# Two graph convolutions whose eight relation products lie in two PSUM banks per column, with the queries moved to the next pass

## The chip, the cores and the metric

The kernel runs on one core of a Trainium2 chip as one program. The metric is the device time of one execution in microseconds (us). Engines that matter here: TensorE (PE: matmuls and transposes, results in PSUM), VectorE (DVE), ScalarE (ACT), GpSimd (POOL: elementwise work, and the issue of indirect DMAs, the gathers) and SyncE (SP: plain DMAs). Each runs its own instructions strictly in the order in which they were written, and waits on semaphores that the others raise.

## What is computed

Fifty thousand nodes with 128 features pass through four graph layers. The change is in the first (two relational convolutions) and at the start of the second (attention over edges). Cut from the reference:

```
def rgcn(x, src, dst, edge_attr, W, root, bias, num_nodes):
    msg = zeros((E, f))
    for r in range(8):
        hr = x @ W[r]
        msg = msg + hr[src] * edge_attr[:, r][:, None]
    agg = segment_sum(msg, dst, num_segments=num_nodes)
    return agg + x @ root + bias

out = gelu(layer_norm(x, ln1_g, ln1_b));   out = rgcn(out, ..., W1, root1, b1)
out = gelu(layer_norm(out, ln2_g, ln2_b)); out = rgcn(out, ..., W2, root2, b2)
...
Q = x @ Wq + bq;  K = x @ Wk + bk;  V = x @ Wv + bv
attn = sum(Q[dst] * K[src], axis=-1) * scale + edge_bias[edge_type]
```

So an edge's message is the source row times each of eight 128 x 128 matrices, each product scaled by the edge's own factor for that relation, all eight added.

## The kernel before

Edges are sorted by target beforehand, and lie as 128 partitions x 400 columns. A **batch** is four columns (512 edges), and each pass runs over 100 batches. The program is a chain of passes (classes and functions below) with a barrier after each; the two convolutions and the pass of the scores follow each other, from 1,709 to 4,906 us of the profile.

`batches(turns, (stage, lag), ...)` writes out an engine's order: in iteration i it emits, in the order of its arguments, each stage for batch i - lag. What stands first in the argument list stands first in each iteration on that engine, and there is no other scheduler.

A convolution's batch goes through these steps. POOL gathers the source rows (L352). PE transposes them (`turn`, L1034), ACT applies the gelu (`transposed`, L1067) into `rows_t`. PE multiplies by the eight matrices, two columns at a time: relations 0 and 1 into `scaled_ps` (L1046), relations 2 to 7 into three banks `y_ps` (L1058), two relations x two columns a bank. ACT scales relation 0 into `starts` and relation 1 into `aside` (`scaled`, L1079). DVE adds the scaled relations 2 to 7 one after the other on top of `starts`, 24 instructions a batch (`add_relations`, L1101). POOL adds `aside` (L1026). DVE then keeps the running sums over the columns (`add_up`, L338), adds the node's own product `root_ps` (`conv`, L1181), takes the norm's statistics (`stats`, L214), and makes the norm's `shift` (L254) from the scale that POOL has rooted (L242); ACT applies the norm (`apply`, L261). PE's own path is `own.turn` (L1151), ACT's gelu (`own_t`, L1158), `own.product` (bias L314, matmuls L321).

The second convolution also adds the old row (`new`, L1442), transposes the normed row (`turn_h`, L1367), and makes queries, keys and values in one 384 wide product a column (`head`, L314 and L1381), which ACT copies out (`evacuate`, L1414) and SP stores to two tables. `Root` is told how many banks `root_ps` has: two in the first convolution, one in the second. So `own.product` of a batch waits for `conv` of two batches earlier in the first, and of the batch before in the second.

The lags matter. DVE's iteration b holds `add_up` and `conv` of batch b-3, `add_relations` of batch b, `stats` of b-3, `shift` of b-4. ACT's iteration b+1 holds `apply` of b-5, then `transposed` of b+1, then `scaled` of batch b. PE's iteration b+1 holds the products of batch b and, in the second convolution, `own.product` of b-2 and `own.turn` of b.

The scores' pass loads the queries from the table, ACT zeroes all but those at a segment's end, DVE spreads them back over the segment, and multiplies them with the keys that POOL gathers (L1489).

## Time and profile before

| what | us |
|---|---|
| median of three runs (9130.03 to 9134.44) | 9131.01 |
| the profiled execution | 9139.67 |
| its span in the trace | 9137.9 |
| first convolution, first to last relation product | 1724.5 to 2793.0 |
| second convolution, first to last relation product | 2848.7 to 4278.9 |
| scores, first to last gather | 4384.7 to 4902.3 |

Over the whole span DVE is busy 73%, PE 67%, POOL 57%, ACT 41%. These shares are means over stages with different limits, so each stage is read by itself below: the busy time of each engine within it, then one batch in order of time, and who waits for whom. A row of the order of time is: start, duration, engine, line, operation, output<-inputs, shapes, how many in a row, and in brackets the engine's idle time before it and who ended that. PEclk is the granted TensorE clock (1.00 is 2.4 GHz, 0.50 is 1.2 GHz).

### The profile page before, as it was taken

Reading aid. Unit: us, or ns where it says so; the run is one execution under the profiler, and the core shown is the slowest. Engines: PE = TensorE matmul, PEld = TensorE weight load, DVE = VectorE, ACT = ScalarE, POOL = GpSimd, SP = SyncE. Lnnn points to the kernel's source line nnn. Section 1 sums busy time; section 2 is a strip of 40 time slices with the busy share of each in tenths; the row PEclk is TensorE's granted clock in tenths of the full one; section 3 lists DMA queues with packets and bytes.
Section 4 is the critical chain, followed back from the end, with each engine's and each line's share of the span. In section 5 each row is a group of like instructions: output and inputs, shape, how many; then the busy total and the mean of one; then the engine's idle time right before and its main releaser. Section 6 shows DMA issues by size and latency. Waiting matters only on the chain. (4 is left out here: it accounts for less than half of the span.)

```text
span 9137.9 us, 111803 instructions
## 1 busy us (share of the span) xinstructions
PE 6157.9 (67%) x25210; PEld 3832.4 (42%) x25210; DVE 6659.7 (73%) x24434; ACT 3717.1 (41%) x9243; POOL 5218.1 (57%) x5059
## 2 busy tenths in 40 slices
PE   4455555488887999999000666666999899966400
PEld 1222222377775666665000455453555444434200
DVE  9988888599997777776466777775666699977500
ACT  0133433244443555554221455554555455544300
POOL 0188888455554545542673666665444466657677
PEclk9877777799998999998555777777999999978755
DMA  0133333433332444444563444444666466667533
GB/s 11 33 110 109 111 109 108 72 99 100 99 98 94 163 160 166 166 162 149 175 202 102 129 132 135 134 130 137 193 190 192 153 209 210 209 200 252 194 105 103
DMA packets 1095132, 1280.37 MB, mean 140 GB/s; under 512 B 274430, under 2 KB 690620, under 8 KB 1094348
## 3 DMA queue, kind: packets, MB, share of 16 engines
q1 hardware_dynamic: 965484, 992.88, 33.9%
q0 software_dynamic: 128992, 280.35, 10.5%
q8 instruction: 216, 3.54, 0.2%
q14 instruction: 440, 3.60, 0.1%
HBM read 600.33 MB, written 672.43 MB: 139 GB/s over the span
## 5 line engine op out<-in xcount | busy, mean ns | idle before, releaser
L352 POOL DMA_INDIRECT unit_a_rows<-h,src_of_edge x400 | 388.3, 971 | 467.2 <-DVE unit_a_sums L338 368.1
L1101 DVE SCALAR_TENSOR_TENSOR second_messages<-second_y_ps,record,second_messages 128x128 f32<-128x128 f32 x2000 | 551.2, 343 | 98.5 <-PE second_y_ps L1058 98.4
L850 PE MATMUL sort_at_ps<-sort_free,sort_hi_t 128*128 128x400 f32 x800 | 489.9, 705 | 163.9 <-DVE sort_place L778 163.9
L1058 PE MATMUL second_y_ps<-second_weights,second_rows_t 128*128 128x256 f32 x2400 | 585.1, 381 | 0.0
L1058 PE MATMUL first_y_ps<-first_weights,first_rows_t 128*128 128x256 f32 x2400 | 559.5, 383 | 0.4 <-DVE first_messages L1101 0.4
L1101 DVE SCALAR_TENSOR_TENSOR first_messages<-first_y_ps,record,first_messages 128x128 f32<-128x128 f32 x2000 | 533.9, 342 | 0.6 <-DVE first_messages L1101 0.4
L1058 PEld LDWEIGHTS second_y_ps<-second_weights,second_rows_t 128*128 128x128 f32 x2400 | 450.7, 191 | 77.5
L1058 PEld LDWEIGHTS first_y_ps<-first_weights,first_rows_t 128*128 128x128 f32 x2400 | 448.3, 190 | 79.6 <-DVE first_messages L1101 21.4
L1026 POOL TENSOR_TENSOR second_messages<-second_messages,second_aside 128x512 f32<-128x512 f32 x100 | 153.7, 1537 | 559.8 <-DVE second_messages L1101 559.1
L352 POOL DMA_INDIRECT unit_b_rows<-unit,src_of_edge x400 | 405.3, 1013 | 115.4 <-issue 114.5
L352 POOL DMA_INDIRECT evolved_rows<-scaled,src_of_edge x400 | 398.9, 997 | 122.0 <-issue 113.8
L1489 POOL DMA_INDIRECT scores_kv<-keys_values,src_of_edge x400 | 397.1, 993 | 121.9 <-issue 110.3
L473 POOL DMA_INDIRECT embedded<-sort_out,slot_of_node x400 | 392.7, 982 | 110.2 <-issue 109.3
L864 POOL DMA_INDIRECT records<-sort_row,sort_place_i x400 | 384.6, 962 | 121.7 <-issue 121.1
L352 POOL DMA_INDIRECT by_number_rows<-by_slot,slot_of_node x400 | 378.3, 946 | 132.0 <-issue 120.1
L352 POOL DMA_INDIRECT second_rows<-z,src_of_edge x400 | 388.0, 970 | 114.6 <-issue 114.2
L352 POOL DMA_INDIRECT first_rows<-z_by_node,src_of_edge x400 | 386.6, 966 | 114.8 <-issue 114.6
L1414 ACT COPY second_qkv<-second_qkv_ps 128x384 f32<-128x384 f32 x401 | 192.6, 480 | 614.5 <-PE second_qkv_ps L1381 614.5
L261 ACT ACTIVATE sort_h<-sort_rows,sort_first_shift,sort_first_scale 128x128 f32<-128x128 f32 x400 | 164.8, 482 | 665.8 <-DVE sort_first_shift L254 665.8
L1601 PE MATMUL softmax_tails_ps<-softmax_diag,ones 128*128 128x512 f32 x8 | 7.3, 1066 | 565.4 <-DVE softmax_diag L1637 560.4
L1381 PE MATMUL second_qkv_ps<-second_w_qkv,second_h_t 128*128 128x384 f32 x802 | 382.7, 560 | 0.0
L261 ACT ACTIVATE first_out<-first_conv,first_norm_shift,first_norm_scale 128x128 f32<-128x128 f32 x401 | 165.2, 482 | 486.1 <-DVE first_norm_shift L254 486.1
(506 smaller groups left out, 19620.7 us busy)
## 6 DMA issues: line engine op xcount, KB each, us to landing
x_h<-second_x_h SPq DMA_DIRECT2D x100, 512.0 KB, 4.2
keys_values<-second_qkv SPq DMA_DIRECT2D x100, 512.0 KB, 5.6
sums_wide<-unit_a_sums SPq DMA_DIRECT2D x100, 384.0 KB, 2.4
z_by_node<-sort_out SPq DMA_DIRECT2D x100, 258.0 KB, 3.8
sort_rows<-in_x SPq DMA_DIRECT2D x100, 256.0 KB, 3.0
first_own<-embedded SPq DMA_DIRECT2D x100, 256.0 KB, 3.7
sums_a<-first_sums SPq DMA_DIRECT2D x100, 256.0 KB
z<-first_out SPq DMA_DIRECT2D x100, 256.0 KB, 2.5
```

Source lines behind the costliest of these rows:

```text
L261: last = act.activation(out[:, j, :], rows[:, j, :], function, bias=self.shift[at.s][:, j:j + 1], scale=self.scale[at.s][:, j:j + 1])
L352: pool.indirect_dma_start(out=slots[at.s][:, j, 0:width], out_offset=None, in_=table[:, :], in_offset=bass.IndirectOffsetOnAxis(ap=numbers ...
L473: pool.indirect_dma_start(out=by_slot[:, :], out_offset=bass.IndirectOffsetOnAxis(ap=g.pos[:, column:column + 1], axis=0), in_=out[at.s][: ...
L850: pe.matmul(at_ps[j % 2][:, :], hi_t[at.s][:, j, :], free[j % 2][:, :], start=True, stop=False)
L864: pool.indirect_dma_start(out=records[:, :], out_offset=bass.IndirectOffsetOnAxis(ap=place_i[at.s][:, j:j + 1], axis=0), in_=row[at.s][:, ...
L1026: pool.tensor_tensor(message, message, self.aside[at.s][:, :, :], ALU.add).then_inc(*self.pool_m.did("message"))
L1058: last = pe.matmul(self.y_ps[h][:, k, :, :], self.rows_t[at.s][:, c + k, :], self.weights[:, a:b, :], start=True, stop=True, skip_group_ch ...
L1101: dve.scalar_tensor_tensor(message, self.y_ps[h][:, k, rel - a, :], at.field(self.g, j, rel), so_far, ALU.mult, ALU.add).then_inc(*self.dv ...
L1381: pe.matmul(qkv_ps[:, :], h_t[at.s][:, j, :], wide[:, :], start=False, stop=True, skip_group_check=True).then_inc(*pe_q.did(f"qkv{j}"))
L1414: act.copy(qkv[at.s][:, j, :], qkv_ps[:, :]).then_inc(*act_q.did(f"qkv{j}"))
L1489: pool.indirect_dma_start(out=kv[at.s][:, j, :], out_offset=None, in_=kv_table[:, :], in_offset=bass.IndirectOffsetOnAxis(ap=g.src[:, colu ...
L1601: pe.matmul(tails_ps[k][half][:, :, :], g.ones[:, :], diag[k][:, heads, :], start=True, stop=True).then_inc(spread, 1)
```

## The change

Four edits. **One:** a column's eight products now come from two matmuls of 512 columns: relations 0 to 3 into `low_ps[k]`, 4 to 7 into `high_ps[k]`, one bank each, k being the column's place in its pair. ACT scales relations 0, 1 and 2 (`starts` and two `aside`s, 12 instructions a batch in place of 8), column by column; DVE adds relations 3 to 7 (20 instructions in place of 24) and waits, for each column's first, for all three of ACT's; POOL adds two `aside`s (two instructions in place of one). **Two:** `add_relations` is split in halves by the pair of columns, and the orders on DVE and PE are rewritten. **Three:** the second convolution makes keys and values alone, two columns per bank (256 wide each). **Four:** the scores' pass loads the normed rows (the second half of each `x_h` row), transposes them, makes the queries, and scales them from PSUM; the table of queries and its stores are gone.

```diff
 class Relations:
-    GROUPS = ((2, 4), (4, 6), (6, 8))
+    HALF = RELATIONS // 2
+    ORDER = (3, 4, 5, 6, 7)
...
+    def free_since(self, pe, at, c, part):
+        if c >= 2:
+            pe.wait_ge(*self.dve_m.after(at, f"part{c - 2}_{part}"))
+        elif at.has(1):
+            pe.wait_ge(*self.dve_m.after(at.back(1), f"part{c + 2}_{part}"))
...
+    def low(self, pe, at, c):
+        pe.wait_ge(*self.act_t.after(at, "rows_t"))
         for k in range(2):
+            self.free_since(pe, at, c + k, self.HALF - 1)
+            pe.matmul(self.low_ps[k][:, :, :], self.rows_t[at.s][:, c + k, :], self.weights[:, 0:self.HALF, :],
+                      start=True, stop=True).then_inc(*self.pe_y.did(f"low{c + k}"))
...
+    def high(self, pe, at, c):
         for k in range(2):
+            self.free_since(pe, at, c + k, RELATIONS - 1)
+            pe.matmul(self.high_ps[k][:, :, :], self.rows_t[at.s][:, c + k, :], self.weights[:, self.HALF:RELATIONS, :],
+                      start=True, stop=True).then_inc(*self.pe_y.did(f"high{c + k}"))
...
+        for k in range(2):
+            act.wait_ge(*self.pe_y.after(at, f"low{c + k}"))
+            act.activation(self.starts[at.s][:, c + k, :], self.low_ps[k][:, 0, :], ACT.Copy,
+                           scale=at.field(self.g, c + k, 0)).then_inc(*self.act_r.did(f"start{c + k}"))
+            for r in (1, 2):
+                last = act.activation(self.aside[r - 1][at.s][:, c + k, :], self.low_ps[k][:, r, :], ACT.Copy,
                                       scale=at.field(self.g, c + k, r))
+            last.then_inc(*self.act_r.did(f"aside{c + k}"))
...
-        pool.tensor_tensor(message, message, self.aside[at.s][:, :, :], ALU.add).then_inc(*self.pool_m.did("message"))
+        pool.tensor_tensor(message, message, self.aside[0][at.s][:, :, :], ALU.add).then_inc(*self.pool_m.did("second"))
+        pool.wait_ge(*self.pool_m.after(at, "second"))
+        pool.tensor_tensor(message, message, self.aside[1][at.s][:, :, :], ALU.add).then_inc(*self.pool_m.did("third"))
...
 def second_convolution  # PE, then DVE
-                batches(g.turns, (tails, 3, 1), (lambda at: r.turn(pe, at), 0), p00, h0,
-                        (lambda at: own.product(pe, at), 3, 1), p01, h1, (turn_own, 1, 1), p20, h2, p21, h3, (turn_h, 7, 1))
+                batches(g.turns, (tails, 3, 1), (lambda at: r.turn(pe, at), 0), (lambda at: r.low(pe, at, 0), 1),
+                        (lambda at: heads(at, 0), 8, 1), (lambda at: r.high(pe, at, 0), 1),
+                        (lambda at: own.product(pe, at), 3, 1), (turn_own, 1, 1), (lambda at: r.low(pe, at, 2), 1),
+                        (lambda at: heads(at, 2), 8, 1), (lambda at: r.high(pe, at, 2), 1), (turn_h, 7, 1))
...
-                batches(g.turns, (lambda at: r.add_up(dve, at), 3), (conv, 3, 1),
-                        (lambda at: r.add_relations(dve, at), 0), (new, 3, 1), (stats, 3, 1),
+                batches(g.turns, (lambda at: r.add_relations(dve, at, 0), 0), (lambda at: r.add_up(dve, at), 3), (conv, 3, 1),
+                        (lambda at: r.add_relations(dve, at, 2), 0), (new, 3, 1), (stats, 3, 1),
...
 def edge_scores  # PE and ACT, new
+                def turn(at):
+                    pe.wait_ge(*got_h.after(at))
+                    transpose_rows(pe, g, at, h_ps[at.s % 2], h[at.s]).then_inc(*pe_h.did("h_ps"))
+                def queries(at):
+                    pe.wait_ge(*act_h.after(at, "h_t"))
+                    rows_times(pe, at, q_ps[at.s % 2], h_t[at.s], weight[:, :], q_bias).then_inc(*pe_q.did("q_ps"))
...
+                batches(turns, (turn, 0), (queries, 1))
...
+                batches(turns, (copy, 0), (ends, 1))
```

The waits of `add_up`, `conv`, `apply`, `own.product` and `own.turn` are unchanged, and so is ACT's order of stages in the first convolution.

VectorE in the first convolution, one iteration between two makings of the norm's shift, before (`first_messages` are the edges' messages, `first_sums` the running sums, `first_conv` the sums with the node's own product):

```order
L254 SCALAR_TENSOR_TENSOR first_norm_shift<-first_norm_moments,first_norm_scale 128x4
L221 BN_AGGR first_norm_moments<-first_norm_stats 128x2 x4
L228 TENSOR_SCALAR first_norm_variance<-first_norm_moments 128x4
L338 SCALAR_TENSOR_TENSOR first_sums<-first_sums,record,first_messages 128x128 x4
L1181 SCALAR_TENSOR_TENSOR first_conv<-first_sums,record,first_root_ps 128x128 x4
L1101 SCALAR_TENSOR_TENSOR first_messages<-first_y_ps,record,first_starts 128x128 x2
L1101 SCALAR_TENSOR_TENSOR first_messages<-first_y_ps,record,first_messages 128x128 x10
```

The same stretch of VectorE in the changed kernel:

```order
L254 SCALAR_TENSOR_TENSOR first_norm_shift<-first_norm_moments,first_norm_scale 128x4
L221 BN_AGGR first_norm_moments<-first_norm_stats 128x2 x4
L228 TENSOR_SCALAR first_norm_variance<-first_norm_moments 128x4
L1110 SCALAR_TENSOR_TENSOR first_messages<-first_low_ps,record,first_starts 128x128 x2
L1110 SCALAR_TENSOR_TENSOR first_messages<-first_high_ps,record,first_messages 128x128 x8
L338 SCALAR_TENSOR_TENSOR first_sums<-first_sums,record,first_messages 128x128 x4
L1189 SCALAR_TENSOR_TENSOR first_conv<-first_sums,record,first_root_ps 128x128 x4
```

The running sums and the addition of the own product stood between the shift and the first relation of the next batch; they now stand behind the first pair's relations.

TensorE in the second convolution, one iteration before, from the transposes of the gathered rows on (`second_root_ps` is the own product, `second_x_ps` the transposed own rows):

```order
L1034 MATMUL second_t_ps<-ident,second_rows 128x128 x4
L1046 MATMUL second_scaled_ps<-second_weights,second_rows_t 128x256 x2
L1058 MATMUL second_y_ps<-second_weights,second_rows_t 128x256 x4
L314 MATMUL second_qkv_ps<-second_b_qkv_parts,second_b_qkv_ones 128x384
L1381 MATMUL second_qkv_ps<-second_w_qkv,second_h_t 128x384
L314 MATMUL second_root_ps<-second_bias_parts,second_bias_ones 128x512
L321 MATMUL second_root_ps<-second_root,second_own_t 128x128 x4
L1058 MATMUL second_y_ps<-second_weights,second_rows_t 128x256 x2
L314 MATMUL second_qkv_ps<-second_b_qkv_parts,second_b_qkv_ones 128x384
L1381 MATMUL second_qkv_ps<-second_w_qkv,second_h_t 128x384
L1151 MATMUL second_x_ps<-ident,second_own 128x128 x4
L1046 MATMUL second_scaled_ps<-second_weights,second_rows_t 128x256 x2
```

The same stretch of TensorE in the changed kernel (`second_kv_ps` are the keys and values):

```order
L1039 MATMUL second_t_ps<-ident,second_rows 128x128 x4
L1055 MATMUL second_low_ps<-second_weights,second_rows_t 128x512 x2
L314 MATMUL second_kv_ps<-second_b_kv_parts,second_b_kv_ones 128x512
L1389 MATMUL second_kv_ps<-second_w_kv,second_h_t 128x256 x2
L1062 MATMUL second_high_ps<-second_weights,second_rows_t 128x512 x2
L314 MATMUL second_root_ps<-second_bias_parts,second_bias_ones 128x512
L321 MATMUL second_root_ps<-second_root,second_own_t 128x128 x4
L1159 MATMUL second_x_ps<-ident,second_own 128x128 x4
L1055 MATMUL second_low_ps<-second_weights,second_rows_t 128x512 x2
```

On TensorE the own product keeps its place ahead of the second pair's products; on VectorE the `conv` that it waits for has moved behind the first pair's relations.

## Rows read from the trace of the kernel before

**Rows 1.** Busy us (instructions) by engine, clock, DMA: inside first, inside second convolution

```profile
1900.00:2700.00 800.00, 704.39 (x3635) 574.80 (x3634) 784.05 (x3117) 388.04 (x1111) 458.49 (x445) 1.00 0.33 98
3000.00:4200.00 1200.00, 1166.63 (x5377) 806.02 (x5376) 922.45 (x3564) 625.23 (x1571) 592.88 (x510) 1.00 0.49 164
```

**Rows 2.** Who waited for whom, whole span: us in total, times, longest

```profile
ACT first_out L261 <- DVE first_norm_shift L254: 486.1, 101, 5.8
...
PE second_root_ps L314 <- DVE second_conv L1181: 55.0, 98, 4.4
```

**Rows 3.** Order of time, one batch of the first convolution

```profile
2299.13 1.27 POOL L1026 TENSOR_TENSOR first_messages<-first_messages,first_aside 128x512 f32<-128x512 f32 x1 [2.84 <-DVE first_messages L1101]
2299.68 0.74 DVE L254 SCALAR_TENSOR_TENSOR first_norm_shift<-first_norm_moments,first_norm_scale 128x4 f32<-128x4 f32 x1
...
2300.51 1.65 ACT L261 ACTIVATE first_out<-first_conv,first_norm_shift,first_norm_scale 128x128 f32<-128x128 f32 x4 [4.92 <-DVE first_norm_shift L254]
...
2300.85 1.51 DVE L338 SCALAR_TENSOR_TENSOR first_sums<-first_sums,record,first_messages 128x128 f32<-128x128 f32 x4
...
2302.82 0.61 ACT L1079 ACTIVATE first_starts<-first_scaled_ps,record 128x128 f32<-128x128 f32 x2
...
2303.51 0.60 DVE L1101 SCALAR_TENSOR_TENSOR first_messages<-first_y_ps,record,first_starts 128x128 f32<-128x128 f32 x2
...
2306.62 0.60 DVE L1101 SCALAR_TENSOR_TENSOR first_messages<-first_y_ps,record,first_starts 128x128 f32<-128x128 f32 x2
...
2309.72 0.86 DVE L214 BATCH_NORM_STATS2 first_norm_stats<-first_conv 128x6 f32<-128x128 f32 x4
...
2310.50 0.73 DVE L254 SCALAR_TENSOR_TENSOR first_norm_shift<-first_norm_moments,first_norm_scale 128x4 f32<-128x4 f32 x1
```

**Rows 4.** Order of time, one batch of the second convolution

```profile
3501.11 0.60 ACT L1079 ACTIVATE second_starts<-second_scaled_ps,record 128x128 f32<-128x128 f32 x2
...
3501.90 0.37 PE L314 MATMUL second_root_ps<-second_bias_parts,second_bias_ones 3*128 3x512 bf16 x1 [0.36 <-DVE second_conv L1181]
...
3503.19 1.03 PE L1058 MATMUL second_y_ps<-second_weights,second_rows_t 128*128 128x256 f32 x4
...
3505.17 0.60 PE L1151 MATMUL second_x_ps<-ident,second_own 128*128 128x128 f32 x4
...
3505.60 1.03 PE L1046 MATMUL second_scaled_ps<-second_weights,second_rows_t 128*128 128x256 f32 x4
...
3506.47 1.89 PE L1058 MATMUL second_y_ps<-second_weights,second_rows_t 128*128 128x256 f32 x8
3506.67 0.63 ACT L1079 ACTIVATE second_starts<-second_scaled_ps,record 128x128 f32<-128x128 f32 x2
...
3508.29 0.33 PE L314 MATMUL second_qkv_ps<-second_b_qkv_parts,second_b_qkv_ones 3*128 3x384 bf16 x1
...
3511.41 0.68 DVE L1442 TENSOR_TENSOR second_x_h<-second_conv,second_old 128x512 f32<-128x512 f32 x1
...
3512.91 0.33 DVE L254 SCALAR_TENSOR_TENSOR second_norm_shift<-second_norm_moments,second_norm_scale 128x4 f32<-128x4 f32 x1
...
3515.57 0.61 ACT L1079 ACTIVATE second_starts<-second_scaled_ps,record 128x128 f32<-128x128 f32 x2
```

**Rows 5.** Order of time in the later attention pass: DVE beside consecutive GpSimd operations

```profile
5502.97 1.05 DVE L254 SCALAR_TENSOR_TENSOR attend_norm_x_shift<-attend_norm_x_moments,attend_norm_x_scale 128x4 f32<-128x4 f32 x1 [3.11 <-POOL attend_norm_x_scale L242]
```

**Rows 6.** The same stretch, GpSimd alone

```profile
5502.91 1.09 POOL L1753 TENSOR_TENSOR attend_messages<-attend_v,attention 128x512 f32<-128x512 f32 x1
5503.96 1.27 POOL L1767 TENSOR_TENSOR attend_h_in<-attend_h_in,attend_bo 128x512 f32<-128x512 f32 x1
```

**Rows 7.** Busy us by engine and clock around a PE gap in the sorting pass

```profile
1004.20:1008.00 3.80, 0.00 (x0) 0.00 (x0) 3.48 (x18) 1.55 (x7) 2.89 (x4) 0.85 0.46 149
1008.00:1013.20 5.20, 4.92 (x13) 2.33 (x13) 3.28 (x15) 0.12 (x1) 4.38 (x6) 0.50 0.09 29
```

**Rows 8.** The scores' gathers, from the page's costliest groups

```profile
L1489 POOL DMA_INDIRECT scores_kv<-keys_values,src_of_edge x400 | 397.1, 993 | 121.9 <-issue 110.3
```

More of the change, by code:

```diff
@@ L1388, in _ @@
[L1388 to L1392 removed]
+                        pe.wait_ge(*act_q.after(at.back(1), "kv2"))
```

253 lines of the change are left out of this document (129 added, 124 removed).

## Prediction

> **What bounds the kernel now.** I read the busy time by stage first, then one batch of each convolution in order of time. In the first convolution VectorE is busy 784 of 800 us and TensorE 704, in the second TensorE 1,167 of 1,200 and VectorE 922; the granted clock is 1.00 in both [rows 1]. So the first is VectorE's, the second TensorE's, and a batch takes 2311.23 - 2300.42 = 10.81 us in the first (from one shift's end to the next, [rows 3]) and 3515.57 - 3501.11 = 14.46 us in the second (between ScalarE's scalings, [rows 4]). What the reader should see next is not a busy share but a distance: in [rows 3] VectorE's shift ends at 2300.42, ScalarE, which has waited 4.92 us for it, starts to apply the norm at 2300.51, and only behind that and the next gelu does it scale the next batch's relations, at 2302.82. VectorE needs these at 2303.51. Between, VectorE had the sums and `conv` to do, from 2300.85 to 2303.51: 2.66 us of work that fills ScalarE's detour almost exactly.
>
> **First convolution, engine work.** VectorE adds 20 relations in place of 24. Twelve take 2306.62 - 2303.51 = 3.11 us [rows 3], 0.26 each, so 4 x 0.26 = 1.04 us a batch would be saved if VectorE stayed the bound. ScalarE gets four more scalings of 0.26 (0.61 for two that overlap), beside VectorE. TensorE's eight matmuls of 512 columns have no row; I price one as four records of 256, 0.87 (3505.60 to 3506.47) to 0.91 us (3506.47 to 3508.29, eight of them) [rows 4], and take 0.91, that is no saving.
>
> **First convolution, the loop.** The order moves the sums and `conv` behind the first pair's relations, ScalarE's order stays. In VectorE's iteration b the first thing is now the first pair of batch b. Its scalings are in ScalarE's iteration b+1, behind `apply` of b-5, which waits for the shift made at the end of VectorE's iteration b-1. So from one shift's end, 0:
> - ScalarE starts scaling at 2302.82 - 2300.42 = 2.40. A column is three scalings, 2 x 0.26 + 0.36 = 0.88; VectorE starts 0.08 later (before: 2303.51 after 2303.43): 3.36. Since only moments and variance are left to do (over by 0.43, the sums' start in [rows 3]), it waits 2.9 us.
> - The pair's other column waits for its own three: 0.78 later, 4.14. Nine more instructions: 6.48.
> - Sums and `conv`, 2.66: 9.14. The second pair, ten by 0.26: 11.74; its products and scalings are made during 3.4 to 9.
> - From the last relation to the shift's end, 2311.23 - 2309.72 = 1.51: **13.25**.
>
> That is 2.44 more a batch. The loop needs a shift five batches earlier, so 95 batches: +232; the first five keep the saving, -5: **+227**.
>
> In that last 1.51 stands the place where GpSimd's second addition bears. A shift of 128 x 4 lasts 0.74 and 0.73, and ends when GpSimd's addition does (2299.13 + 1.27 = 2300.40) [rows 3]. Two additions now follow each other. Whether the shift slips in after the first, or waits for both, is 1.27 + 0.1 us. In [rows 5, 6] a shift that met one GpSimd operation ended at 5504.02, when that one did (5504.00), though the next had begun at 5503.96; so I take the first and keep the other as a rival. The variance will wait for the second addition instead, but it is covered by VectorE's 2.9 us wait. The Trainium skill, "SBUF — State Buffer", section "Who interferes with whom", says that a VectorE instruction with two SBUF inputs and a GpSimd instruction that reads SBUF exclude each other, and the first to issue holds the port for its whole length. By that rule a waiting shift is held once, not twice, as the rows have it, and the sum stays; a hold through both would add about 130 us in each convolution.
>
> **Second convolution, engine work.** TensorE loses the queries: four columns of 1.0 us each become two pairs of bias 0.33 [rows 4] and four records of 256 (0.91), 2.5 in all, 1.5 us a batch saved if TensorE stayed the bound. SP issues one store less a batch, off the path.
>
> **Second convolution, the loop.** The same detour through ScalarE is there, and a second one. The own product waits for `conv` of the batch before (one bank). Before, `conv` came first in VectorE's iteration, and that wait cost 55.0 us in 98 batches [rows 2]. Now `conv` follows the first pair, and behind the own product in TensorE's order stand the own transposes and the second pair's products, and ScalarE's gelu of those transposes stands ahead of the second pair's scalings. From one shift's end (3512.91 + 0.33 = 3513.24), 0:
> - Scaling starts 3515.57 - 3513.24 = 2.33; first column done and taken: 3.29; the other: 4.07; nine more: 6.41; sums and `conv` (2.66 from [rows 3]): 9.07, last result and hand-over 0.2: 9.25.
> - Own product 3503.19 - 3501.90 = 1.29: 10.54. Own transposes 3505.60 - 3505.17 = 0.43: 10.97.
> - TensorE now runs on: two low products 1.82, keys and values of a pair 0.33 + 0.91, two high products 1.82: 15.85. A reader starts 0.16 after a product's slot (3506.67 - 3505.60 = 1.07 against 0.91): 16.0. ScalarE's six scalings fit in between.
> - VectorE's last column then has relation 4 and six more instructions behind it: 7 x 0.26, 17.83.
> - From the last relation over `new` and statistics to the shift's end, 3513.24 - 3511.41 = 1.83: **19.66**.
>
> That is 5.20 over 14.46, and 95 x 5.20 = **+494** at full clock.
>
> **The clock.** In that loop TensorE has nothing to do for some 7 us a batch, from its last first-pair product (about 2) to `conv` (9.25). In [rows 7] a gap of 3.8 us without TensorE work is followed by 5.2 us in which 4.92 are busy at a granted 0.50. If each batch's gap does that, 5.2 us of work go at half speed, 2.6 us more a batch, and the stretch begins with the own product, all of it on the loop: 95 x 2.6 = **+247**. The bounds are 0 and this; I take this, since the gap is longer than the row's. The Trainium skill, "TensorE: Matmul & The Clock Gate", section "HAM oscillation — how this bites in real kernels", says of a loop whose matmuls wait in each turn that each turn starts throttled. By that rule the 247 stand, as the rows have it; with a held clock they go. In the first convolution TensorE's gaps stay near the one of today, 10.81 x (1 - 704/800) = 1.3 us, which leaves the clock at 1.00 [rows 1]: taken at 0. The bound on the other side: at half clock the second pair's four products, begun at 3.5, last 7.3 and reach VectorE at 10.96 where it wants the last at 9.92, 1.0 a batch or 100 us.
>
> **Scores.** GpSimd sets the pace: 400 gathers of (397.1 + 121.9)/400 = 1.30 us are 519 us [rows 8], the whole pass. Added per batch are four transposes, a bias, four matmuls on TensorE (0.43 + 0.33 + 1.0, at half clock 3.5 us), a copy of under 0.8 on ScalarE, each below the 5.2 us of a batch; products may come later, but a gather waits for the product of four batches earlier, 15 us of room. The rows come in pieces of half a row; priced at 0, with 0 to 20 us kept for it.
>
> **Sum.** 227 + 494 + 247 = 968. On the profiled execution's 9139.67 that is 10,108; the median is 8.7 lower: **10,100**.
>
> **The rivals.**
> - *The clock stays up.* 10,100 - 247 = 9,853. For it: the loop has other TensorE work within 11 us. Against: [rows 7]. 0.25.
> - *The shift waits for both additions.* 95 x 1.37 in each convolution: 10,100 + 260 = 10,360. Against: [rows 5, 6]. 0.12.
> - *The second detour is covered* (the own product finds `conv` done). Then the second convolution's loop is 9.07 + 2.6 + 1.83 = 13.5, below 14.46: -91; with +227, 9,267. Against: TensorE's place of the own product. 0.04.
> - *The other side: no loop closes.* One mechanism: ScalarE gets to each `apply` with the shift already made, 2.9 us or more before VectorE is through with its variance. Then the engines bound: 10.81 - 1.04 in the first, 14.46 - 1.5 in the second: -104 - 150, 8,877. Against: ScalarE waits 4.92 us for the shift now, it is on its heels. This is also the case in which the change does what its parts promise. 0.04.
>
> **How the numbers follow.** The forecast has 0.55. The range runs from the clock that stays up with 50 us for shorter hand-overs, 9,800, to both additions with half of the first's clock bound, 10,400; it leaves out the last two rivals and a little of each side. A measurement here tells about 0.2% from no change: faster 0.04, within 0.01, slower 0.95.
>
> **What would show it.** First convolution: VectorE's first relation of a pair idle some 2.9 us after ScalarE's aside, period near 13.2. Second: TensorE's own product idle some 7 us after `conv`, VectorE idle for the second pair's aside, clock well below 1.00, period near 22. Scores: still some 520 us. If VectorE shows no idle time ahead of its first pair, the argument is wrong.

## The result

The changed kernel takes **10,005.9 us** (median of four runs, 10,001.6 to 10,008.1) against 9,132.4 us for the kernel before (9,130.0 to 9,134.4): the ratio is 1.096, with a 95% interval of 1.094 to 1.098. The prediction was 10,100 us, with a range of 9,800 to 10,400. Direction, both detours and the clock came as predicted; the sum was 94 us too high, and the section on the prediction says which terms that was.

Where the time went is read from five rows, first of the kernel before, then of the changed one. The first four give the first and the last start of a convolution's first products (100 batches; the columns are count, shortest/median/longest in ns, first to last start, and shape).

```profile
L1046 PE MATMUL first_scaled_ps<-first_weights,first_rows_t x800: 379/379/634, 1722.8 to 2789.7; 128*128 128x256 f32 x160
L1046 PE MATMUL second_scaled_ps<-second_weights,second_rows_t x800: 379/379/635, 2847.0 to 4275.2; 128*128 128x256 f32 x160
```

The same tiles' counterparts after the change, and the scores' gathers:

```profile
L1055 PE MATMUL first_low_ps<-first_weights,first_rows_t x800: 592/593/1192, 1720.1 to 2993.8; 128*128 128x512 f32 x160
L1055 PE MATMUL second_low_ps<-second_weights,second_rows_t x800: 592/593/1062, 3053.9 to 5182.8; 128*128 128x512 f32 x160
L1498 POOL DMA_INDIRECT scores_kv<-keys_values,src_of_edge x400: 952/957/1432, 5250.9 to 5772.4; - x134
```

The first convolution goes from 1,066.9 to 1,273.7 us (+206.8), the second from 1,428.2 to 2,128.9 (+700.7). Divided by the 99 steps between the first batch and the last, that is 12.87 us a batch for 10.78, and 21.50 for 14.43 (one batch read 10.81 and 14.46 before, [rows 3, 4]). From the second's last such product to the scores' first gather 109.5 us (before: 4,275.2 to 4,384.7) become 68.1: -41.4. The gathers take 521.5 us from first to last for 517.6: +3.9. The rest of the program moves by under 4 us in each piece, and the pieces add up to the difference of the two spans, 10,004.6 - 9,137.9 = 866.7 us.

Inside the two convolutions (length, then busy us and instructions of PE, PEld, DVE, ACT and POOL, then the granted clock, DMA share and GB/s):

```profile
1900.00:2900.00 1000.00, 774.67 (x2544) 374.92 (x2543) 806.57 (x2927) 490.08 (x1466) 577.58 (x540) 0.97 0.27 82
3300.00:5000.00 1700.00, 1150.40 (x3659) 648.72 (x3658) 862.02 (x3031) 625.11 (x1638) 657.20 (x554) 0.81 0.27 97
```

Against [rows 1], VectorE was busy 98% of the first convolution and is now busy 81%; TensorE was busy 97% of the second and is now busy 68%, at a lower clock. No engine bounds either pass any more. What took their place stands in the waits of the whole span (us in total, times, longest):

```profile
DVE second_messages L1110 <- ACT second_aside L1084: 876.9, 398, 6.2
...
PE second_root_ps L314 <- DVE second_conv L1189: 692.7, 98, 8.8
```

The own product's wait for `conv` was 55.0 us in as many waits [rows 2].

**One batch of the first convolution**, in order of time, answers to [rows 3]:

```profile
2300.30 1.26 POOL L1029 TENSOR_TENSOR first_messages<-first_messages,first_aside 128x512 f32<-128x512 f32 x1 [4.11 <-DVE first_messages L1110]
...
2300.85 0.73 DVE L254 SCALAR_TENSOR_TENSOR first_norm_shift<-first_norm_moments,first_norm_scale 128x4 f32<-128x4 f32 x1
...
2301.64 1.27 POOL L1031 TENSOR_TENSOR first_messages<-first_messages,first_aside 128x512 f32<-128x512 f32 x1
2301.68 1.65 ACT L261 ACTIVATE first_out<-first_conv,first_norm_shift,first_norm_scale 128x128 f32<-128x128 f32 x4 [6.38 <-DVE first_norm_shift L254]
2301.91 1.03 DVE L228 TENSOR_SCALAR first_norm_variance<-first_norm_moments 128x4 f32<-128x4 f32 x1
...
2303.98 0.36 ACT L1081 ACTIVATE first_starts<-first_low_ps,record 128x128 f32<-128x128 f32 x1
...
2304.88 0.35 DVE L1110 SCALAR_TENSOR_TENSOR first_messages<-first_low_ps,record,first_starts 128x128 f32<-128x128 f32 x1 [1.95 <-ACT first_aside L1084]
...
2307.98 1.50 DVE L338 SCALAR_TENSOR_TENSOR first_sums<-first_sums,record,first_messages 128x128 f32<-128x128 f32 x4
...
2310.43 0.60 DVE L1110 SCALAR_TENSOR_TENSOR first_messages<-first_low_ps,record,first_starts 128x128 f32<-128x128 f32 x2
...
2313.80 0.74 DVE L254 SCALAR_TENSOR_TENSOR first_norm_shift<-first_norm_moments,first_norm_scale 128x4 f32<-128x4 f32 x1
```

The reader is to follow the circle. The shift ends at 2301.58, with the first of GpSimd's two additions. `apply` follows at once, then the gelu, then the first scaling at 2303.98, 2.40 after the shift. VectorE has only moments and variance to make meanwhile; then, with nothing else in its order, it waits 1.95 us and starts the pair at 2304.88. The sums, which before lay between the shift and this point, now come at 2307.98, the second pair at 2310.43, and the next shift ends at 2314.54: 12.96 us later.

**One batch of the second**, in order of time, answers to [rows 4]:

```profile
3900.00 0.32 DVE L254 SCALAR_TENSOR_TENSOR second_norm_shift<-second_norm_moments,second_norm_scale 128x4 f32<-128x4 f32 x1
...
3902.65 0.35 ACT L1081 ACTIVATE second_starts<-second_low_ps,record 128x128 f32<-128x128 f32 x1
...
3908.07 1.12 DVE L1189 SCALAR_TENSOR_TENSOR second_conv<-second_sums,record,second_root_ps 128x128 f32<-128x128 f32 x4
...
3909.33 0.58 PE L314 MATMUL second_root_ps<-second_bias_parts,second_bias_ones 3*128 3x512 bf16 x1 [7.08 <-DVE second_conv L1189]
...
3912.56 3.37 PE L1055 MATMUL second_low_ps<-second_weights,second_rows_t 128*128 128x512 f32 x4
...
3915.43 0.35 DVE L1110 SCALAR_TENSOR_TENSOR second_messages<-second_low_ps,record,second_starts 128x128 f32<-128x128 f32 x1 [6.24 <-ACT second_aside L1084]
...
3922.45 0.33 DVE L254 SCALAR_TENSOR_TENSOR second_norm_shift<-second_norm_moments,second_norm_scale 128x4 f32<-128x4 f32 x1
```

TensorE stands still for 7.08 us until `conv` ends, then VectorE for 6.24 us until the second pair's products have been made and scaled. The two products that fill two banks take 3.37 us here; the next batch's first two, at 3919.73 and at full clock, take 1.88. The clock around the gap (columns as above):

```profile
3902.30:3909.30 7.00, 0.00 (x0) 0.00 (x1) 5.11 (x18) 2.46 (x8) 4.40 (x5) 0.71 0.57 211
3909.30:3914.50 5.20, 5.17 (x16) 3.73 (x17) 0.00 (x0) 0.78 (x1) 0.00 (x0) 0.50 0.00 0
```

It falls inside the gap, and all the work of the next 5.2 us goes at 1.2 GHz, as after the gap in [rows 7]. This batch takes 22.45 us; its neighbours range from 21.03 to 22.68, since the clock comes back sooner in some: right behind each of the 24 gaps from 3,800 to 4,304 us it is 0.50, and the 5.2 us there have a mean of 0.50 to 0.68.

### The profile page after: what moved, and what is told of

It is laid out like the page before. It is cut to its first block and busy times, and to the rows that moved or that the text cites. A ratio compares the mean times of both kernels' runs of the same rounds, so it can differ in the third digit from the quotient of the medians.

```text
span 10004.6 us, 107126 instructions
## 1 busy us (share of the span) xinstructions
PE 6612.5 (66%) x23114; PEld 3646.2 (36%) x23114; DVE 6651.2 (66%) x23646; ACT 3916.0 (39%) x9945; POOL 5469.4 (55%) x5258
## 3 DMA queue, kind: packets, MB, share of 16 engines
q8 instruction: 199, 3.26, 0.1%
## 5 line engine op out<-in xcount | busy, mean ns | idle before, releaser
L1110 DVE SCALAR_TENSOR_TENSOR second_messages<-second_low_ps,record,second_starts 128x128 f32<-128x128 f32 x400 | 140.1, 351 | 876.9 <-ACT second_aside L1084 876.9
L1110 DVE SCALAR_TENSOR_TENSOR second_messages<-second_high_ps,record,second_messages 128x128 f32<-128x128 f32 x1600 | 440.4, 343 | 147.9 <-PE second_high_ps L1062 147.7
L1055 PE MATMUL first_low_ps<-first_weights,first_rows_t 128*128 128x512 f32 x800 | 413.7, 643 | 180.0 <-DVE first_messages L1110 180.0
L314 PE MATMUL second_root_ps<-second_bias_parts,second_bias_ones 3*128 3x512 bf16 (+1 forms) x101 | 57.7, 571 | 692.7 <-DVE second_conv L1189 692.7
L1055 PE MATMUL second_low_ps<-second_weights,second_rows_t 128*128 128x512 f32 x800 | 461.9, 709 | 0.0
L1110 DVE SCALAR_TENSOR_TENSOR first_messages<-first_high_ps,record,first_messages 128x128 f32<-128x128 f32 x1600 | 430.9, 342 | 2.2 <-PE first_high_ps L1062 2.1
L1062 PE MATMUL first_high_ps<-first_weights,first_rows_t 128*128 128x512 f32 x800 | 393.8, 615 | 39.0 <-DVE first_messages L1110 39.0
L1166 ACT ACTIVATE second_own_t<-second_x_ps,second_offset,second_gain 128x512 f32<-128x512 f32 (+1 forms) x101 | 78.2, 774 | 796.4 <-PE second_x_ps L1159 796.4
L1062 PE MATMUL second_high_ps<-second_weights,second_rows_t 128*128 128x512 f32 x800 | 376.7, 593 | 0.0
```

Of the source, the lines that this page charges most:

```text
L314: return pe.matmul(out, self.ones[:, :], self.parts[:, 0:n], start=True, stop=False, skip_group_check=True)
L1055: pe.matmul(self.low_ps[k][:, :, :], self.rows_t[at.s][:, c + k, :], self.weights[:, 0:self.HALF, :], start=True, stop=True).then_inc(*sel ...
L1062: pe.matmul(self.high_ps[k][:, :, :], self.rows_t[at.s][:, c + k, :], self.weights[:, self.HALF:RELATIONS, :], start=True, stop=True).then ...
L1110: dve.scalar_tensor_tensor(message, product, at.field(self.g, j, rel), so_far, ALU.mult, ALU.add).then_inc(*self.dve_m.did(f"part{j}_{rel}"))
L1166: act.activation(self.own_t[at.s][:, 0:at.n, :], self.x_ps[at.s][:, 0:at.n, :], ACT.Gelu, bias=self.r.offset[:, 0:1], scale=self.r.gain[:, ...
```

## The experiments

The theory has two waits that close on themselves (loops), one through ScalarE's `apply` in both convolutions and one through the own product in the second, and the clock that the second's gap costs. The first rival is that the new instructions are dear by themselves. Ten kernels were run. The medians are compared with runs of the kernel before on the same chip; the times per batch are taken as in the section above.

| kernel | us | ratio to before, 95% interval | first, us a batch | second, us a batch |
|---|---|---|---|---|
| changed kernel | 10,005.9 | 1.096 (1.094 to 1.098) | 12.87 | 21.50 |
| VectorE's old order | 9,349.0 | 1.024 (1.022 to 1.025) | 12.52 | 15.21 |
| `apply` late | 9,547.1 | 1.045 (1.044 to 1.047) | 10.43 | 19.26 |
| own product late | 9,179.5 | 1.005 (1.003 to 1.007) | 12.87 | 13.09 |
| own product late, two buffers | 9,578.4 | 1.049 (1.047 to 1.051) | 12.86 | 17.09 |
| both late | 8,840.4 | 0.968 (0.966 to 0.970) | 10.43 | 12.24 |
| gap filled | 9,784.7 | 1.071 (1.070 to 1.073) | 12.86 | 19.32 |
| queries' part alone | 9,028.9 | 0.988 (0.987 to 0.990) | 10.78 | 13.81 |
| one addition | 9,999.6 | 1.095 (1.093 to 1.096) | 12.86 | 21.52 |
| old order, `apply` late | 9,345.3 | 1.023 (1.021 to 1.025) | 12.50 | 15.18 |
| shift early | 8,948.7 | 0.979 (0.977 to 0.981) | 10.49 | 13.13 |

**`apply` late.** In both convolutions, ScalarE's order, here the first's:

```
-                batches(g.turns, (apply, 6, 1), (lambda at: r.transposed(act, at), 0), (numbers, 0),
-                        (lambda at: r.scaled(act, at, 0), 1), (lambda at: own.transposed(act, at), 1, 1),
+                batches(g.turns, (lambda at: r.transposed(act, at), 0), (numbers, 0),
+                        (lambda at: r.scaled(act, at, 0), 1), (apply, 6, 1), (lambda at: own.transposed(act, at), 1, 1),
...
```

> The changed kernel with one step of ScalarE moved in both convolutions: apply stands behind the first pair's scalings, so that these no longer wait for the shift; VectorE's and TensorE's orders stay as changed. Theory (loops): the first convolution's only loop opens, 10.5 us a batch in place of 12.9; the second keeps the detour of the own product, 16.8 us at full clock to 19.4 with a slow clock in place of 21.5: 9,330 to 9,580 us. VectorE's idle time ahead of a pair's first relation goes in the first convolution; TensorE's wait of the own product for conv stays in the second. Rival (costs): above 9,900 us.

Measured 9,547 us. One step of ScalarE, moved behind the first pair's scalings, takes the first convolution from 12.87 to 10.43 us a batch, with every new instruction still there; that loop is shown, and the rival falls. The second keeps the own product's wait. Inside the first, then the second convolution (columns as before; VectorE is the third pair):

```profile
1900.00:2600.00 700.00, 642.74 (x2215) 316.53 (x2215) 690.35 (x2555) 433.15 (x1277) 501.24 (x471) 1.00 0.35 102
3000.00:4600.00 1600.00, 1220.98 (x3852) 686.15 (x3851) 895.17 (x3198) 670.10 (x1722) 695.93 (x587) 0.85 0.31 108
```

VectorE is back at 99% in the first; in the second the clock is still low.

**Own product late.** TensorE's order in the second convolution, and four buffers for `own_t` there:

```
-                        (lambda at: own.product(pe, at), 3, 1), (turn_own, 1, 1), (lambda at: r.low(pe, at, 2), 1),
-                        (lambda at: heads(at, 2), 8, 1), (lambda at: r.high(pe, at, 2), 1), (turn_h, 7, 1))
+                        (turn_own, 1, 1), (lambda at: r.low(pe, at, 2), 1), (lambda at: heads(at, 2), 8, 1),
+                        (lambda at: r.high(pe, at, 2), 1), (lambda at: own.product(pe, at), 3, 1), (turn_h, 7, 1))
...
-        own = Root(w, g, r, z_table, root, bias, [x_ps] * SLOTS, 1, 2)
+        own = Root(w, g, r, z_table, root, bias, [x_ps] * SLOTS, 1, 2, SLOTS)
```

> The changed kernel with the second convolution's own product moved to the end of TensorE's iteration, behind the second pair's products, and its transposed input in four buffers in place of two (with two, the gelu would wait for the own product of two batches before, which is the same detour by another way). Nothing else is changed. Theory (loops): the first convolution stays at 12.9 us a batch; in the second only the detour through apply is left, 13.5 to 14.5 us, with the clock up, since TensorE has no long gap left: 9,180 to 9,400 us. Rival (costs): above 9,900 us. Rival (the detour through apply is what makes the second's loop, and the own product only stands in it): 18 us or more a batch, above 9,600 us.

Measured 9,179.5 us, a hair under the lower end of the loops' range: 12.87 us a batch in the untouched first convolution, and 13.09 in the second, where 13.5 to 14.5 were expected. Inside the second convolution:

```profile
3200.00:4200.00 1000.00, 957.63 (x3567) 513.13 (x3567) 806.78 (x2954) 586.57 (x1596) 642.62 (x542) 1.00 0.46 160
```

The clock is at 1.00 again. So the whole loss of 700.7 us in the second convolution hung on the place of one step in TensorE's order and on the buffers behind it: with the detour through `apply` still there, the pass is 1,428.2 - 1,296.1 = 132 us shorter than before.

**Own product late, two buffers.** The same move of the own product, without the four buffers.

> The own product at the end of TensorE's iteration as in the third experiment, but with two buffers for its transposed input, as in the changed kernel. Theory (the same wait by another way): ScalarE's gelu into these buffers waits for the own product of two batches before, which stands right behind conv, and the second pair's scalings stand behind that gelu; a batch of the second convolution takes 17 to 19 us and some gap stays on TensorE, in all 9,550 to 9,800 us. Rival (the place alone did it, the buffers are idle room): 13.1 us a batch, 9,170 to 9,200 us.

Measured 9,578.4 us, 17.09 us a batch in the second convolution. The wait for `conv` has come back as another one, in the waits of 3,300 to 4,600 us:

```profile
ACT second_own_t L1166 <- PE second_root_ps L321: 474.1, 75, 7.5
DVE second_messages L1110 <- ACT second_aside L1084: 468.6, 302, 4.7
```

ScalarE's gelu waits for the own product of two batches before, which waits for `conv`, and the second pair's scalings stand behind that gelu. The rival, that the place alone did it, falls: the move gives 427 us, the two further buffers 399.

**Both late.** The edits of `apply` late and of own product late with four buffers together.

> Both moves: apply behind the first pair's scalings in both convolutions, and the second's own product at the end of TensorE's iteration with four buffers for its input. All new instructions and VectorE's new order stay. Theory (loops): no loop closes, the engines bound: 10.4 us a batch in the first convolution and 12.1 to 13 in the second, 8,850 to 8,990 us, below the kernel before. Rival (costs): above 9,900 us. Rival (the clock is low for another reason than the gap): second convolution above 15 us a batch, some 9,200 us.

Measured 8,840.4 us, 0.968 of the kernel before, just under the expected range. Inside first and second convolution:

```profile
1900.00:2600.00 700.00, 642.38 (x2220) 316.81 (x2220) 690.47 (x2557) 432.27 (x1273) 501.31 (x471) 1.00 0.35 102
3000.00:3900.00 900.00, 900.00 (x3428) 491.18 (x3427) 782.49 (x2845) 592.57 (x1532) 624.92 (x520) 1.00 0.48 171
```

The engines bound both passes: VectorE 690 of 700 us, TensorE 900 of 900. In order of time the first convolution shows the loop open:

```profile
2310.28 0.74 DVE L254 SCALAR_TENSOR_TENSOR first_norm_shift<-first_norm_moments,first_norm_scale 128x4 f32<-128x4 f32 x1
...
2310.80 0.37 ACT L1081 ACTIVATE first_starts<-first_low_ps,record 128x128 f32<-128x128 f32 x1
...
2311.34 1.02 DVE L228 TENSOR_SCALAR first_norm_variance<-first_norm_moments 128x4 f32<-128x4 f32 x1
...
2311.56 1.64 ACT L261 ACTIVATE first_out<-first_conv,first_norm_shift,first_norm_scale 128x128 f32<-128x128 f32 x4
...
2312.28 0.59 DVE L1110 SCALAR_TENSOR_TENSOR first_messages<-first_low_ps,record,first_starts 128x128 f32<-128x128 f32 x2
```

ScalarE scales while the shift is being made, `apply` finds the shift done, and VectorE's first pair has no idle time ahead of it. The variance still takes 1.02 us, and with VectorE as the bound nothing covers that any more.

**Gap filled.** In the second convolution, a step `fill` ahead of the own product in TensorE's order; it writes into the bank that the own transposes overwrite later:

```
...
+                    for _ in range(26):
+                        pe.matmul(x_ps[:, 0, :], g.ident[:, :], g.ident[:, :], start=True, stop=True)
...
-                        (lambda at: own.product(pe, at), 3, 1), (turn_own, 1, 1), (lambda at: r.low(pe, at, 2), 1),
+                        (fill, 1), (lambda at: own.product(pe, at), 3, 1), (turn_own, 1, 1), (lambda at: r.low(pe, at, 2), 1),
```

> The changed kernel with 26 extra products of 128 columns (of the identity by itself, into a bank that the own transposes overwrite) put into TensorE's gap of the second convolution, between the first pair's products and the own product's wait. Nothing that is needed waits for them and they end before conv does. They keep TensorE at work in some 6 of the 7 us of the gap. Theory (the low clock lies on the loop): the clock stays at 1.00 and a batch takes 19.7 to 20.4 us in place of 21.5, in all 9,800 to 9,900 us. Rival (the slow products lie beside other work): within 40 us of 10,006.

Measured 9,784.7 us, 221 below the changed kernel and 15 below the expected range. Two stretches of one batch, the gap with its filling and the 5 us behind it, and two own products in order of time:

```profile
3492.00:3501.00 9.00, 7.79 (x58) 6.62 (x56) 6.48 (x24) 4.32 (x12) 6.18 (x7) 1.00 0.64 227
3501.00:3506.00 5.00, 4.94 (x23) 3.17 (x24) 0.70 (x2) 2.52 (x7) 0.00 (x0) 1.00 0.07 16
```

```profile
3501.06 0.37 PE L314 MATMUL second_root_ps<-second_bias_parts,second_bias_ones 3*128 3x512 bf16 x1 [1.26 <-DVE second_conv L1189]
...
3520.53 0.37 PE L314 MATMUL second_root_ps<-second_bias_parts,second_bias_ones 3*128 3x512 bf16 x1 [1.27 <-DVE second_conv L1189]
```

With work in the gap the clock stays at 1.00, and these two own products are 19.47 us apart (19.32 in the mean of the pass, with its start). So the clock cost 2,128.9 - 1,913.1 = 216 us of the second convolution (first to last product start, as above), and the detours the other 485. This is also the batch that the prediction put together at full clock, 19.66.

**VectorE's old order.** In both convolutions, here the first:

```
-                batches(g.turns, (lambda at: r.add_relations(dve, at, 0), 0), (lambda at: r.add_up(dve, at), 3), (conv, 3, 1),
-                        (lambda at: r.add_relations(dve, at, 2), 0), (stats, 3, 1),
+                batches(g.turns, (lambda at: r.add_up(dve, at), 3), (conv, 3, 1),
+                        (lambda at: r.add_relations(dve, at, 0), 0), (lambda at: r.add_relations(dve, at, 2), 0),
...
```

> The changed kernel with VectorE's old order alone put back in both convolutions (sums and conv ahead of both pairs' relations); all new instructions stay. Theory (loops): both loops open, since the sums and conv fill ScalarE's way from the shift to the first scalings again, and the own product finds conv early: first convolution 10.8 to 11.7 us a batch in place of 12.9, second 13 to 15 in place of 21.5, in all 9,050 to 9,250 us. Rival (costs: the longer products, the six scalings a pair and GpSimd's second addition are dear by themselves, in any order): above 9,900 us.

Measured 9,349 us, a miss of both: 657 us of the loss come back, but the first convolution stays at 12.52 us a batch, where 10.8 to 11.7 were expected, and the second at 15.21. In order of time one batch of the first convolution:

```profile
2302.02 0.70 DVE L1110 SCALAR_TENSOR_TENSOR first_messages<-first_low_ps,record,first_starts 128x128 f32<-128x128 f32 x2
...
2302.51 3.26 PE L1055 MATMUL first_low_ps<-first_weights,first_rows_t 128*128 128x512 f32 x4 [1.94 <-DVE first_messages L1110]
...
2305.02 0.35 DVE L1110 SCALAR_TENSOR_TENSOR first_messages<-first_low_ps,record,first_starts 128x128 f32<-128x128 f32 x1 [0.23 <-ACT first_aside L1084]
...
2306.73 0.35 DVE L1110 SCALAR_TENSOR_TENSOR first_messages<-first_low_ps,record,first_starts 128x128 f32<-128x128 f32 x1 [1.36 <-ACT first_aside L1084]
...
2307.99 1.90 DVE L1110 SCALAR_TENSOR_TENSOR first_messages<-first_high_ps,record,first_messages 128x128 f32<-128x128 f32 x7 [0.51 <-PE first_high_ps L1062]
```

The second pair's products go into the banks of the first pair, so TensorE starts them only when VectorE has taken relation 3 of the first (1.94 us idle), and VectorE then waits between the columns, 0.23, 1.36 and 0.51 us. Together that is 2.10 us, about what lies between 12.52 and the 10.43 us of `apply` late. The sums between the pairs, as the change has them, are what gives TensorE that time. Around TensorE's gap the clock:

```profile
2301.00:2302.50 1.50, 0.00 (x0) 0.02 (x1) 1.49 (x7) 1.50 (x7) 1.16 (x2) 1.00 0.39 153
2302.50:2306.40 3.90, 3.89 (x5) 1.62 (x6) 2.64 (x10) 1.99 (x7) 2.72 (x3) 0.57 0.71 196
```

So the low products behind the gap take 3.26 us in place of 1.88, and part of VectorE's waits can be the clock's. How much of the 2.10 us the shared banks would cost at full clock, no run separates.

**Old order, `apply` late.** Both edits shown above, to separate these banks from `apply`.

> VectorE's old order as in the first experiment, and apply behind the first pair's scalings as in the second. The old order alone left the first convolution at 12.5 us a batch, where 10.8 to 11.7 were expected. Theory (banks): with a pair's products in the same four banks as the next pair's, VectorE waits between the pairs for TensorE, whatever ScalarE does: the first convolution stays at 12.2 to 12.6 us, in all 9,290 to 9,360 us. Rival (the detour through apply still held the old order): the first convolution goes to 10.5 us, below 9,160 us.

Measured 9,345.3 us: 12.50 us a batch in the first convolution, as the theory of the banks has it, where the new order with the same `apply` takes 10.43. So VectorE's old order fails for a reason of its own, and not through `apply`; the share of the clock in it stays open, as above.

**Shift early.** VectorE's order, here the second's; there TensorE's own product is moved behind `r.low(pe, at, 2)`. In the first convolution the sums and `conv` stay behind the first pair, and only the second pair moves, behind the shift:

```
-                batches(g.turns, (lambda at: r.add_relations(dve, at, 0), 0), (lambda at: r.add_up(dve, at), 3), (conv, 3, 1),
-                        (lambda at: r.add_relations(dve, at, 2), 0), (new, 3, 1), (stats, 3, 1),
+                batches(g.turns, (lambda at: r.add_up(dve, at), 3), (conv, 3, 1),
+                        (lambda at: r.add_relations(dve, at, 0), 0), (new, 3, 1), (stats, 3, 1),
...
-                        (lambda at: norm.add_eps(dve, at), 3, 1))
+                        (lambda at: norm.add_eps(dve, at), 3, 1), (lambda at: r.add_relations(dve, at, 2), 0))
```

> Another way to open the loops, with ScalarE's order left as changed: VectorE makes the statistics, the shift, moments and variance between the two pairs' relations, ahead of the second pair, in both convolutions; in the second the sums and conv stand ahead of the first pair again, and TensorE's own product stands behind the second pair's low products. Theory (loops: what counts is that ScalarE finds the shift made): ScalarE has ten relations, 2.6 us, to go through apply and the gelu; first convolution 10.4 to 10.7 us a batch, second 12.8 to 13.5: 8,880 to 8,980 us. Rival (the shift is made too late for ScalarE anywhere behind the first pair): the first convolution stays above 12 us, above 9,080 us.

Measured 8,948.7 us, 10.49 and 13.13 us a batch, all inside the expected ranges. The loop opens from VectorE's side as well, so it was the distance from the shift to the scalings that counted, and not ScalarE's order by itself.

**One addition.** GpSimd's second addition is left out, and with it relation 2 of every message:

```
...
-        pool.tensor_tensor(message, message, self.aside[0][at.s][:, :, :], ALU.add).then_inc(*self.pool_m.did("second"))
-        pool.wait_ge(*self.pool_m.after(at, "second"))
-        pool.tensor_tensor(message, message, self.aside[1][at.s][:, :, :], ALU.add).then_inc(*self.pool_m.did("third"))
+        pool.tensor_tensor(message, message, self.aside[0][at.s][:, :, :], ALU.add).then_inc(*self.pool_m.did("third"))
```

> The changed kernel without GpSimd's second addition, so that relation 2 is left out of the messages; ScalarE still scales it. Theory (the shift waits for the first addition alone, and what waits for the second is covered): within 30 us of 10,006. Rival (both additions stand on the loops, 1.37 us a batch in each convolution): 9,720 to 9,780 us.

Measured 9,999.6 us, 6 below the changed kernel. Two of VectorE's groups in the second convolution, first of the changed kernel (busy us, mean ns | idle before it), over 1,600 us:

```profile
L1110 DVE SCALAR_TENSOR_TENSOR second_messages<-second_low_ps,record,second_starts 128x128 f32<-128x128 f32 x292 | 102.4, 351 | 660.2 <-ACT second_aside L1084 660.2
...
L228 DVE TENSOR_SCALAR second_norm_variance<-second_norm_moments 128x4 f32<-128x4 f32 x73 | 74.3, 1018 | 2.6 <-DVE second_norm_moments L221 0.2
```

and without the second addition:

```profile
L1108 DVE SCALAR_TENSOR_TENSOR second_messages<-second_low_ps,record,second_starts 128x128 f32<-128x128 f32 x292 | 102.4, 351 | 722.1 <-ACT second_aside L1082 722.1
...
L228 DVE TENSOR_SCALAR second_norm_variance<-second_norm_moments 128x4 f32<-128x4 f32 x73 | 12.4, 170 | 2.6
```

The variance gets 62 us shorter, and VectorE waits 62 us longer for its first pair: in the loop the second addition was covered, to the microsecond.

**The queries' part alone.** The kernel before with the change's last two parts; its relations, their orders and the single addition stay. In TensorE's order of the second convolution:

```
-                batches(g.turns, (tails, 3, 1), (lambda at: r.turn(pe, at), 0), p00, h0,
-                        (lambda at: own.product(pe, at), 3, 1), p01, h1, (turn_own, 1, 1), p20, h2, p21, h3, (turn_h, 7, 1))
+                batches(g.turns, (tails, 3, 1), (lambda at: r.turn(pe, at), 0), p00, h0,
+                        (lambda at: own.product(pe, at), 3, 1), p01, (turn_own, 1, 1), p20, h2, p21, (turn_h, 7, 1))
```

> The kernel before with the change's last two parts alone: keys and values in pairs of columns, and the queries made in the scores' pass; products, scalings, additions and VectorE's order stay as before. Theory (parts priced one by one): the first convolution stays at 10.8 us a batch, the second, TensorE's, goes from 14.46 by 1.5 us to 13.0, the scores stay within 20 us: 8,970 to 9,020 us. Rival (the scores' pass pays for the queries): above 9,050. Rival (another wait is next late in the second convolution): 9,050 to 9,130.

Measured 9,028.9 us, 109 below the kernel before in its runs, between the ranges: a batch of the second convolution takes 13.81 us where 13.0 were expected. In the waits of the whole span:

```profile
PE second_root_ps L314 <- DVE second_conv L1181: 139.8, 98, 4.4
```

The own product now waits 139.8 us for `conv`, for 55.0 [rows 2]: with less to do, TensorE runs into the same wait that the full change makes long. Of the 109 us, 41 don't come from the batches at all but from the end of the pass: here too 68.1 us lie between the last product and the scores' first gather (109.5 before). In that end eight batches' keys and values are still to be made, with one bank handed back and forth. TensorE in order of time, the kernel before, with the bias that opens each turn:

```profile
4329.58 0.47 PE L314 MATMUL second_qkv_ps<-second_b_qkv_parts,second_b_qkv_ones 3*128 3x384 bf16 x1 [0.87 <-ACT second_h_t L1406]
...
4341.55 0.47 PE L314 MATMUL second_qkv_ps<-second_b_qkv_parts,second_b_qkv_ones 3*128 3x384 bf16 x1 [0.87 <-ACT second_h_t L1406]
```

and with the pairs:

```profile
4240.09 0.37 PE L314 MATMUL second_kv_ps<-second_b_kv_parts,second_b_kv_ones 3*128 3x512 bf16 x1 [0.92 <-ACT second_h_t L1409]
...
4245.14 0.37 PE L314 MATMUL second_kv_ps<-second_b_kv_parts,second_b_kv_ones 3*128 3x512 bf16 x1 [0.92 <-ACT second_h_t L1409]
```

A batch takes 11.97 us with four turns of the bank and 5.05 with two. The clock differs as well: it is granted at 0.50 from 4,330 to 4,342 us of the kernel before, and at 1.00 from 4,240 to 4,245 us here, so what the fewer turns give by themselves is not separated.

## Why the prediction was right, and where its sizes were off

- **First convolution, the loop: right.** The step priced 2.40 us from the shift to the scalings, 3.36 to VectorE's first pair, 4.14 to the other column and 6.48 to the sums. The trace has 2.40, 3.30, 4.06 and 6.40. The term that was too long is the sums with `conv`: 2.66 us were read between two starts of [rows 3], and here they take 2310.43 - 2307.98 = 2.45. The 2.9 us that VectorE was to wait are 1.95, since the held variance fills part of them. So 13.25 was 12.87 in the mean, and +227 was +207. That VectorE would gain nothing from four relations fewer holds; with the loop open it does gain, but 0.35 us a batch (10.43) and not the 1.04 that were priced.
- **GpSimd's second addition: right.** The shift ends with the first addition (2300.30 + 1.26 = 2301.56, and the shift at 2301.58), the variance waits for the second, and VectorE's later wait covers that; the run with one addition shows it for the loop. The Trainium skill, "SBUF — State Buffer", section "Who interferes with whom", has VectorE and GpSimd lock each other out of the shared port for a whole instruction. The trace agrees, with 1,018 ns for a variance that takes 170 without the second addition, and it adds that the shift, which waited during the first of two additions in a row, ended with it and did not wait for the second.
- **Second convolution, the loop: right.** +494 was forecast at full clock and +485 was measured with the gap filled; the batch is 19.47 us for 19.66. Both halves of it are shown by the two late kernels. The places of the steps agree too: scalings 2.33 after the shift, as forecast, and the own product 9.01 for 9.25.
- **The clock: right, a little too large.** 247 was forecast, from one gap in another pass, and 216 measured. In the batch above the work behind the gap costs just what the step says, 5.17 us of work at half clock, but in some batches the clock is back sooner (0.50 to 0.68 over the 5.2 us). The Trainium skill, "TensorE: Matmul & The Clock Gate", section "HAM oscillation — how this bites in real kernels", describes a loop that starts throttled in each turn because it waits in each; this trace agrees with its 0.50 right behind each of the 24 gaps read, and the filled gap, at 1.00, shows that it is the gap.
- **Scores: right.** 0 to 20 us were kept, and the gathers take 3.9 us more.
- **Not priced: the end of the second convolution**, -41.4 us. The prediction counted batches and left out what drains after the last one. It is the queries' part that brings it.
- **Engine work: near in sum, by luck.** The rival in which no loop closes, 8,877 us, is close to the 8,840 of the kernel with both moves, but its terms were not right. The first convolution is 34.8 us shorter there (first to last product start, as above), where 104 were priced: the rival left out that the variance, held by GpSimd's second addition, takes 1.02 us in place of 0.17, which takes back 0.85 of the 1.04 us a batch (an estimate from these two durations; the second addition was not left out of that kernel). The second convolution is 216.8 us shorter, where 150 were priced; TensorE is busy all the time there, so that the 55.0 us of waits for `conv` went too, and the rest is open. The end of the pass gives another 38.3. The queries' part alone does not give the 1.5 us a batch that TensorE saves, since the next wait is right behind it: 0.62.

So 227 + 494 + 247 = 968 against 207 + 485 + 216 = 908 in the convolutions, and 866.7 with the shorter end of the pass and the small rest.

## What to carry to other kernels

Before a step is moved in one engine's order, follow the other engines' orders around the circle: what was filler between a result and its use may be the only thing that hides another engine's detour, and here 2.5 us of sums did that work. When a change to a tuned kernel costs time, look for the one wait that closes the loop before undoing the change: two steps moved by a few places, with two more buffers, turned a loss of 9.6% into a gain of 3.2%, where putting the old order back still lost 2.4%. And a wait that is moved can come back by another way: two buffers in place of four took back half of what the own product's move gave.

## What was not expected of the hardware

- A short gap can take the clock too. With VectorE's old order TensorE's gaps in the first convolution are 1.94 us, and the 3.9 us behind one went at a granted 0.57, 0.91 over the pass (the row 2302.50:2306.40). The prediction took gaps of 1.3 us to leave the clock at 1.00, and the changed kernel, with gaps of 1.89 us in the same place, kept it at 0.97; so the gap's length alone does not tell. What decides between them was not settled here.
- Work whose results nobody reads can be worth its time: 26 small products a batch, put into a gap on the loop, made the changed kernel 221 us faster.
